# Four graph layers on eight cores: the output product, the join and the moments take other places in a message step

**Profile.** The page is one execution under the profiler, slowest core; times in us unless marked ns, Lnnn a source line. Parts: engine busy times, 40 slices in busy tenths (PEclk is TensorE's granted clock), DMA queues, the critical chain, the costliest instruction groups (busy, mean ns, idle before and its releaser), DMA issues.

```text
span 478.2 us, 7166 instructions; the slowest of 8 cores (475.0 to 478.2 us)
## 1 busy us (share of the span) xinstructions
PE 428.2 (90%) x2578; PEld 157.8 (33%) x2578; DVE 385.3 (81%) x394; ACT 263.3 (55%) x473; POOL 229.0 (48%) x317
## 2 busy tenths in 40 slices
PE   3889999999989799688999899999999998998883
PEld 2233333233323242233233333333333323332342
DVE  5899989989998988969799561887644479999886
ACT  3247665565444266678587486677666633453323
POOL 1678888788862678990023000001024015798451
PEclk9999999999999889799999999999999999999995
DMA  3740000000000000000000000000000000000001
GB/s 99 187 143 12 13 13 10 19 9 12 15 10 1 1 1 1 1 0 1 0 0 1 0 1 1 1 1 0 0 1 11 5 9 10 10 10 16 1 1 44
DMA packets 12489, 8.05 MB, mean 17 GB/s; under 512 B 10272, under 2 KB 11296, under 8 KB 12456
## 3 DMA queue, kind: packets, MB, share of 16 engines
q1 hardware_dynamic: 11672, 6.20, 5.0%
q0 software_dynamic: 352, 1.08, 0.8%
q10 hardware_dynamic: 432, 0.33, 0.3%
HBM read 4.72 MB, written 0.52 MB: 11 GB/s over the span
## 4 chain that ended last, share of the span: by engine, by line
PE 55%; DVE 24%; issue 9%; ACT 6%; POOL 3%; DMA 2%; DVEq 0%; ACTq 0%; POOLq 0%
PE wide L1078 21%; DVE pairs L606 18%; PE sums_b L457 7%; PE wide L410 4%; PE sums_b L1097 3%; PE side L1097 3%; POOL pool_tile L874 3%; PE misc L376 2%; PE sums_b L891 2%; PE misc L374 2%; PE side L891 2%; ACT pool_tile L1085 2%; DMA rows<-in_row_pack 1%; PE side L410 1%; DVE pairs L862 1%
## 5 line engine op out<-in xcount | busy, mean ns | idle before, releaser
L606 DVE TENSOR_TENSOR pairs<-wide,c_neg 128x1024 f32<-128x1024 f32 x130 | 153.3, 1213 | 11.2 <-PE wide L410 10.2
L1078 PE MATMUL wide<-pairs,w 128*128 128x512 f32 x256 | 121.3, 608 | 1.3 <-ACT pairs L1061 1.3
L457 PE MATMUL sums_b<-pairs,windows 128*32 128x512 f32 x768 | 102.9, 609 | 0.9 <-DVE pairs L606 0.7
L1043 DVE TENSOR_TENSOR pairs<-p,q 128x2048 f32<-128x2048 f32 (+1 forms) x33 | 73.5, 2245 | 34.6 <-PE wide L1078 24.6
L1085 ACT ACTIVATE pool_tile<-wide,cols 128x1024 f32<-128x1024 f32 x64 | 71.0, 1115 | 39.5 <-PE wide L1078 39.0
L606 DVE TENSOR_TENSOR pairs<-side,c_neg 128x1024 f32<-128x1024 f32 x46 | 55.9, 1216 | 19.1 <-PE side L410 19.1
L1078 PEld LDWEIGHTS wide<-pairs,w 128*128 128x128 f32 x256 | 45.0, 189 | 69.4 <-issue 64.1
L410 PE MATMUL wide<-spread,sel 64*128 64x512 bf16 x280 | 52.5, 392 | 11.2 <-DVE pairs L606 10.5
L557 ACT ACTIVATE r_sb<-sums_b,block_of 128x128 f32<-128x128 f32 x92 | 26.3, 368 | 48.8 <-PE sums_b L457 48.8
L432 POOL TENSOR_TENSOR pool_tile<-pool_tile,c_pos 128x1024 f32<-128x1024 f32 x16 | 37.9, 2366 | 16.8 <-ACT pool_tile L422 16.6
L862 DVE TENSOR_TENSOR pairs<-p,wide 128x2048 f32<-128x2048 f32 x19 | 42.3, 2276 | 1.0 <-ACT wide L832 1.0
(11 more groups left out here) (199 smaller groups left out, 577.1 us busy)
## 6 DMA issues: line engine op xcount, KB each, us to landing
spread<-parts SPq DMA_DIRECT2D x142, 16.0 KB
w<-in_mats SPq DMA_DIRECT2D x1, 768.0 KB, 10.3
rows<-in_row_pack SPq DMA_DIRECT2D x1, 640.0 KB, 8.9
adj_rows<-in_adj_rows_d POOLq DMA_DIRECT2D x1, 512.0 KB, 5.6
adj_loops<-in_adj_diag POOLq DMA_DIRECT2D x1, 512.0 KB, 6.2
x<-in_x_nodes SPq DMA_DIRECT2D x1, 512.0 KB, 9.9
x_t<-in_x_feats SPq DMA_DIRECT2D x1, 384.0 KB, 7.7
adj_blocks<-in_adj_cross SPq DMA_DIRECT2D x1, 320.0 KB, 5.7
```

The costliest lines, as they stand in the source:

```text
L457: m = nc.tensor.matmul(near_sums[32 * q:32 * q + 32, :], windows[:, s % 4, q, 32 * k:32 * k + 32], pairs[:, pairs_slot(s, k), at * CH:(at ...
L606: nc.vector.tensor_tensor(pairs[:, pairs_slot(s, k), b * 2 * CH:(b + 1) * 2 * CH].rearrange("p (h i d) -> p h i d", h=2, d=D), near_bank(n ...
L1043: nc.vector.tensor_tensor(out_of[:, rows_of], a[:, rows_of], c[:, rows_of], ALU.add) \
L1078: m = nc.tensor.matmul(wide[h][:, c * CH:(c + 1) * CH], w[:, W2C, :], forms[:, form_slot("l2", tile), (2 * h + c) * CH:(2 * h + c + 1) * C ...
```

**Starting point.**

| what | value |
|---|---|
| time, median of the runs | 479.99 us |
| profiled execution: its time, its span | 480.94 us, 478.2 us |
| TensorE busy | 428.2 us (90%) |
| VectorE busy | 385.3 us (81%) |
| ScalarE busy | 263.3 us (55%) |
| GpSimd busy | 229.0 us (48%) |
| granted TensorE clock, the slowest core | 0.972 |
| L606, seven or eight tiles a step | 1213 ns each to 1216 ns each |

**Task.**

```python
def _L0_gnn_ref(node_feats, adj_mask, w1, b1, w2, b2):   # two message layers
    h = node_feats
    for l in range(n_layers):
        ai = jnp.einsum('bnd,od->bno', h, w1[l][:, :d])
        aj = jnp.einsum('bnd,od->bno', h, w1[l][:, d:])
        m = jax.nn.relu(ai[:, :, None, :] + aj[:, None, :, :] + b1[l])
        m = jnp.einsum('bijd,od->bijo', m, w2[l]) + b2[l]
        h = h + (m * adj_mask[..., None]).sum(axis=2)
    return h
...
def _L2_gnn_ref(x, adj, W1, b1, W2, b2, gamma, beta):
    h = jax.nn.relu(hi[:, :, None, :] + hj[:, None, :, :] + b1)
    y = _layernorm(jnp.einsum('bijk,kl->bijl', h, W2) + b2)
    return jnp.einsum('bij,bijh->bih', adj, y)
```

**Change tried.** In ring steps only: the output product of step s-2 moves from behind the projections (`k == 1`) to behind the third weigh that TensorE does in the step (`k == 2`), and waits for the copies of the projections of step s+2 out of the same PSUM bank. ScalarE copies that output behind the projection copies and the window instead of ahead of them. GpSimd splits step s+2 first and joins step s-2 behind it. VectorE takes the moments of step s-3 behind its second tile place of step s instead of those of s-2 behind the third; the last ring step of each stretch takes one more unit at its end.

```diff
@@ -477,6 +477,8 @@
 
         def near_output(pe, s):
             pe.wait_ge(near["rt_out"], s + 1)
+            if near_ring(s + 2):
+                pe.wait_ge(near["c_out"], s + 5)
             nc.tensor.matmul(near_t, rt_sb[:, s % 2, :], near_weights(s)[2], start=True, stop=True) \
                 .then_inc(near["o_filled"], 1)
 
@@ -502,7 +504,7 @@
                 near_spread(pe, s, two)
             if k == 1 and s + 2 < last:
                 near_project(pe, s + 2)
-            if k == 1 and s - 2 >= first:
+            if k == 1 + near_ring(s) and s - 2 >= first:
                 near_output(pe, s - 2)
             if k == 3 and s > first:
                 if s == 1:
@@ -612,6 +614,16 @@
             n, u = (2 if l2b(s) else 0), s % NU
             v.wait_ge(near["x_new"], s + 1)
             nc.vector.bn_stats(halves[:, n, u, :], x[:, u, :]).then_inc(stats_done[n][group_of(n, u)], 1)
+
+        def near_stats_by(v, s, k):
+
+            first, last_ring = (NEAR_L0, NEAR - 3) if l2b(s) else (NU, NEAR_L0 - 3)
+            if near_ring(s):
+                at = s - 3 if k == 0 and near_ring(s - 1) else s - 2 if (s, k) == (last_ring, 3) else -1
+            else:
+                at = s - 2 if k == 2 else -1
+            if at >= first:
+                near_stats(v, at)
 
         def near_split(eng, s):
 
@@ -719,10 +731,12 @@
                 near_base(g_eng, s - 2)
             if s - 1 >= first:
                 near_select(g_eng, s - 1)
-            if s - 2 >= first:
+            if s - 2 >= first and not near_ring(s):
                 near_join(g_eng, nc.gpsimd, s - 2)
             if s + 2 < last:
                 near_split(g_eng, s + 2)
+            if s - 2 >= first and near_ring(s):
+                near_join(g_eng, nc.gpsimd, s - 2)
 
         def near_flatten(eng, s, part, signal):
 
@@ -1334,8 +1348,7 @@
                 for k in range(4):
                     for b in range(2):
                         near_form(s, k, b, v)
-                    if k == 2 and s - 2 >= NU:
-                        near_stats(v, s - 2)
+                    near_stats_by(v, s, k)
                     if (s, k) == (1, 1):
                         v.wait_ge(loaded["nodes"], 16)
                         nc.vector.tensor_reduce(node[:, :, SUM_ADJ], adj_nodes[:, :, :], AX.X, ALU.add) \
@@ -1399,8 +1412,7 @@
                         l2_invert(v, 1, 1)
                     if s == NEAR_L0 + 1 and k < 2:
                         l2_invert(v, 1, 2 + k)
-                    if k == 2 and s - 2 >= NEAR_L0:
-                        near_stats(v, s - 2)
+                    near_stats_by(v, s, k)
                     if (s, k) == (NEAR_L0 + GU + 1, 3):
                         norm_var(v, 2, 0)
                     if (s, k) == (NEAR_L0 + GU + 2, 1):
@@ -1452,8 +1464,11 @@
                 if s == NU + GU + 3:
                     l1_lin_act(act, 0, 2)
                 near_act_sums(act, s)
-                near_act_out(act, s)
+                if not near_ring(s):
+                    near_act_out(act, s)
                 near_act_in(act, s)
+                if near_ring(s):
+                    near_act_out(act, s)
                 if s == 2:
                     act.wait_ge(sum_adj_ready, 1)
                     nc.scalar.activation(degree[:, :], node[:, :, SUM_ADJ], ACT.Copy, bias=1.0 + 1e-6) \
```

**Estimate beforehand.** VectorE and TensorE were taken to hold each other in each ring step. 480.0 - 3.3 (output product) - 1.0 (moments) = 475.7 us, put at 475.9 for a little loss at the ring's end; range 474.4 to 478.8 us.

**After the run.** New time over old: 0.9964, so close to no change.

The changed kernel takes 478.48 us, the kernel before 480.1 us on the same chip. The ratio is 0.9964, with a 95% interval of 0.9954 to 0.9975: 1.7 us faster (0.0036 x 480.1, interval 1.2 to 2.2), where 4.1 us were forecast. The time lies inside the predicted range of 474.4 to 478.8 us, but more than half of the forecast gain is missing. The profiled execution took 478.75 us, its span is 475.9 us.

The account below looks back on a forecast made before the run.

Parts of the forecast that it names:

- the new order on GpSimd: In ring steps, split before join: it need only keep off the chain, nothing reads the joined x at once; gain nothing.
- these two moments: At the ends of the two stretches of ring steps: one set of moments given back each, leaving five net of seven.
- a ring step falls from 8.64 to 8.42 us: Ring step loop of VectorE and TensorE: moving the output product takes 0.22 us off the chain.
- the forecast term for 15 steps: Output product in twelve ring steps of the first two message layers and three of the last: 15 x 0.22 = 3.3 us.
- The 0.2 us set aside for the ends of the ring: Where the ring ends and TensorE's own work sets the pace, a little may be lost: 475.9 instead of 475.7 us.
- 0.16 us of slack: TensorE in a ring step: 0.38 us idle later in the step, less 0.22 us for the moved output product.
- The moments: VectorE, behind the second tile: 0.20 us falls into idle time in seven ring steps, five net, 1.0 us gained.
- The strongest way to the other side: TensorE waits for ScalarE's projection or output copies, half a microsecond in each of 15 steps: about 482 us.

**Why the prediction was right and where it was wrong.**

**The main cause of the small gain is a wait that the change itself made.** It puts GpSimd's join of the old x and the new output behind the split (five operations that cut a projection into bf16 parts), and it lets VectorE take one more set of moments at the end of the last ring step of each stretch (steps 13 and 21), from an x that this late join has yet to write. VectorE stood idle for 0.56 us at the first of these places and for 1.32 us at the second. From the projections of step 13 to the first reciprocal the kernel took 11.61 us where it had taken 11.04 us, from those of step 21 12.39 us instead of 11.03 us. With the join put back ahead of the split in those two steps alone, these were 10.95 and 10.97 us (2.1 us less together), and the kernel took 476.37 us instead of 478.48 us, 2.1 us less. With the join first in all steps it took 476.29 us.

**The step of the prediction that failed** is that the new order on GpSimd only had to keep off the chain, since nothing reads the joined x at once; it was put at no cost. That holds for the middle of a stretch, where the moments are taken three steps back. It does not hold at its ends, where they are taken of step s-2 in the very step that joins it. The forecast counted these two moments as work of 0.20 us each and never asked when their input is there. What the runs showed in its place is a loss of 2.1 us. The rows for it were at hand: the split takes GpSimd 2.2 us, and the join was moved behind it. That the range held the time was luck: it was drawn for other losses.

**That a ring step falls from 8.64 to 8.42 us was right.** VectorE and TensorE hold each other there, and the output product was 0.22 us of that chain. With this part alone moved, the kernel took 475.94 us against 479.89 us, ratio 0.9921 (0.9902 to 0.9941); its steps and ends add up to 3.3 us in the traces (154.70 to 151.39 us for both stretches, median of the cores), the forecast term for 15 steps. The 0.2 us set aside for the ends of the ring were not lost: from the projections of step 13 to the reciprocal the kernel with this part alone took 10.82 instead of 11.04 us.

**How much TensorE had left was wrong, without a cost.** It was forecast that TensorE would lose the same 0.22 us in the new place and keep 0.16 us of slack. In the new place, alone behind a weigh (the eight matmuls that weigh and sum a part of the tiles), the product takes 0.42 us of TensorE. The slack of 0.38 us before was used up by 0.22 us of shorter step and 0.20 us of longer product (0.42 us in all; the spread behind the old wait gives the rest back, 0.39 us on the chain with the wait and 0.32 us without it), and the chain then ran through TensorE alone for whole steps. That the step came out at 8.42 us all the same was luck, because TensorE's work and VectorE's shortened loop happen to meet there; by these rows a further cut on VectorE's side alone would give nothing. In the page of the profile VectorE's share of the chain that ended last fell from 24% to 10%.

The Trainium skill, page "TensorE: Matmul & The Clock Gate", section "Step-by-step: what each phase is for", says that TensorE can pull a weight load ahead of matmuls in flight. The trace agrees for a product behind other products: in the kernel before, behind the projections, the load of the output product began at 61.90 us and the product at 62.01 us. In the changed kernel, behind a weigh, load and product both began at 62.45 us, with the loader idle for 0.84 us before. Why it isn't pulled ahead there, and whether that is the whole of the 0.20 us, no run shows.

**The moments were right in kind and too large in size.** 0.19 us left each ring step with moments (8.83 to 8.64 us with the moments alone moved, by the starts of the projections). But the two moments given back at the ends cost more than 0.20 us each, since an aggregation right behind them waits for them: it starts 0.32 us behind their start, a tile 0.19 us. In the traces they gave 0.6 to 0.7 us where 1.0 us was forecast: both stretches of ring steps took 154.07 us with the moments alone moved, against 154.70 us, and 150.71 us with output product and moments moved, against 151.39 us with the output product alone (medians of the cores). In the time of the kernel this isn't resolved. The moments alone gave 479.32 us against 479.89 us, ratio 0.9993 (0.9978 to 1.0007), which no difference fits too; and on top of the output product the ratio was 0.9924 with them and 0.9921 without. The part of the kernel between the two stretches, which nothing here changed, took from 270.8 to 273.5 us in the traces, from core to core, and that hides so small a gain.

**The strongest way to the other side did not come.** It was that TensorE would stand for ScalarE's later copies. In the changed kernel's ring steps no row shows TensorE idle for a copy of ScalarE's, and GpSimd, whose join needs the output's copy, did not wait for it in a ring step either with the join put first.

In sum, forecast against traces: output product 3.3 us against 3.3; moments 1.0 against 0.7; the late join 0 against a loss of 2.1. That leaves 1.9 us; both stretches together fell from 154.70 to 152.85 us, and the kernel's time by 1.7 us.

**What to carry to other kernels.**

When a change puts an operation later in the order of an engine, look up each reader of what it writes, at the first and last rounds of a loop too; a reader moved by the same change is the first to suspect. Price a product by its new neighbour: the same instruction took 0.22 us of TensorE behind other products and 0.42 us behind a weigh. When parts of a change are independent, time them alone, and compare the stretch that they change beside the whole time: here one part gave 3.3 us, one 0.7 us that only the stretch shows, and one took away 2.1 us.

**What the runs showed of the hardware.**

- The first product behind a weigh (a group of eight matmuls with weights of 128x32) takes 0.42 us of TensorE's chain where it is two matmuls of fp32: the projection at 68.53 us as well as the output product at 70.95 us. A single matmul there, the turn at 72.90 us (L360), takes 0.26 us. Behind another product the output product took 0.22 us.
- On VectorE a dependent aggregation started 0.31 to 0.33 us behind the start of the moments that it waits for, an independent tile 0.19 to 0.20 us behind their start; the moments themselves last 0.28 to 0.29 us.
- In the last stretch GpSimd works through a whole ring step: its additions begin 8.57 us apart in the changed kernel and 8.56 us with the join put back in two steps (418.36 and 426.92 us), while TensorE's steps are 8.42 us. In three steps that lag cost next to nothing: in step 21 TensorE waited 0.20 us for GpSimd's selection, and the way from the projections to the reciprocal was 10.97 us against 10.95 us in step 13 (join put back in both). By these rows GpSimd would set the step in a longer stretch, which no run tried.
